# All of Z in two parts, normalization half a round later and in place, in a graph layer with seven relations

### What does this kernel compute?

```python
# x: 16 graphs x 512 nodes x 128; adj: 16 x 512 x 512; W: 7 x (128 + 16) x 128; W_edges: 7 x 16
A_list = [A, A, shifted, A^T, A^T, shifted^T, eye]
HW  = einsum('bnf,rfo->rbno', x, W[:, :128]) + einsum('rd,rdo->ro', W_edges, W[:, 128:])[:, None, None, :]
AHW = einsum('rbnm,rbmo->rbno', stack(A_list), HW)
out = layernorm(x + max(AHW, axis=0) + b)        # over the last axis, eps 1e-5
```

### Which lines change?

- All four chunks of Z are multiplied in two parts (`SPLIT_Z` has 1, 2, 3, 0), so GpSimd makes a fourth remainder of a in each round.
- ScalarE now rounds the row sums straight into `sum_parts` (`round_sums`, after its last `at_hi` and before the rounding of Z); GpSimd only makes their remainder.
- ScalarE now makes variance + eps and the negative mean (`constants`); GpSimd's power and shift for graph g-2 stand at the start of round g, and ScalarE normalizes graph g-2 in two pairs of chunks, around the rounding of Y.
- `t` is doubled, normalized in place and stored from there; the `o` and `sums_hi` tiles are gone. The residual waits for the store of two graphs before.
- ScalarE's order of rounding a changes, and SyncE's store for a graph is issued a round later.

```diff
-WHOLE_Z, SPLIT_Z = (0,), (1, 2, 3)
+SPLIT_Z = (1, 2, 3, 0)
...
-        o = ring("o", 2, [P, C, OUT])
-
-        sums_hi = sb("sums_hi", [P, 2 * C], F32R)
+
+        t = ring("t", 2, [P, C, OUT])
...
                 after(sp, a_lo_done, len(SPLIT_Z) * (g - 3))
-                after(sp, z_mm, g - 2)
                 if g == 3:
+
+                    sp.wait_ge(z_mm, 1)
                     sp.wait_ge(at0_tr, C)
...
-                if g > 0:
-                    store(g - 1)
+                if g > 1:
+                    store(g - 2)
+            store(GRAPHS - 2)
...
+            def round_sums(g):
+
+                n = 2 * C
+                for s in a_hi_done:
+                    act.wait_ge(s, g + 1)
+                act.wait_ge(at_hi_done if g else at0_done, C * max(g, 1))
+                act.wait_ge(pads_done, 5)
+                after(act, sums_tr, g - 1)
+                after(act, parts_done, g - 1)
+                parts = sum_parts[g % 2][:].bitcast(F32R).rearrange("p (b a n) -> p b a n", a=2, n=n)
+                act.activation(parts[:, :, 0, :], sums[g % 2][:].rearrange("p (a n) -> p a n", a=1).to_broadcast([P, 8, n]),
+                               ACT.Copy).then_inc(sums_hi_done, 1)
+
+            def constants(g):
+                act.wait_ge(mean_done, C * (g + 1))
+                after(act, rstd_done, g)
+                act.activation(var_eps[:], mean_var[:, :, 1], ACT.Identity, bias=eps[:, 0:1]).then_inc(var_done, 1)
+                after(act, shift_done, g)
+                act.activation(neg_mean[:], mean_var[:, :, 0], ACT.Copy, scale=-1.0).then_inc(neg_mean_done, 1)
...
             def normalize(g, chunks=range(C)):
                 act.wait_ge(shift_done, g + 1)
-                after(act, stored[g % 2], 32 * (g // 2))
                 for j in chunks:
-                    act.activation(o[g % 2][:, j, :], t[:, j, :], ACT.Identity, bias=shift[:, j:j + 1],
+                    act.activation(t[g % 2][:, j, :], t[g % 2][:, j, :], ACT.Identity, bias=shift[:, j:j + 1],
                                    scale=rstd[:, j:j + 1]).then_inc(o_done, 1)
...
                 for k in OWN:
                     split_at(g, k)
+                round_sums(g)
                 split_z(g)
                 if more:
                     split_xt(g + 1)
+                    round_x(g + 1)
                     if g == 1:
                         split_a(g + 1, 1)
-                    split_a(g + 1, 2)
-                    round_x(g + 1)
                 spread_sums(g, (0, 1))
                 start_max(g)
                 spread_sums(g, (2, 3))
                 if g + 2 < GRAPHS:
                     load_blocks(g + 2)
+                if g > 1:
+                    normalize(g - 2, (0, 1))
+                if more:
+                    split_a(g + 1, 2)
+                split_y(g)
+                if g > 1:
+                    normalize(g - 2, (2, 3))
                 if more:
                     split_a(g + 1, 3)
-                split_y(g)
-                if more:
+                    split_a(g + 1, 0)
                     for k in AHEAD:
                         split_at(g + 1, k)
-                    split_a(g + 1, 0)
-                normalize(g - 1)
+                constants(g - 1)
                 if g + 2 < GRAPHS:
                     split_a(g + 2, 1)
+            normalize(GRAPHS - 2)
             normalize(GRAPHS - 1, LAST_ON_SCALAR)
             for n, j in enumerate(LAST_ON_SCALAR):
                 act.wait_ge(o_done, C * (GRAPHS - 1) + n + 1)
-                act.dma_start(out_chunks_d[GRAPHS - 1][j], o[1][:, j, :]).then_inc(stored_last, 16)
+                act.dma_start(out_chunks_d[GRAPHS - 1][j], t[1][:, j, :]).then_inc(stored_last, 16)
 
         @block.vector
         def _(dve):
...
             def add_residual(g):
                 dve.wait_ge(back_tr, g + 1)
                 dve.wait_ge(xb_done, g + 1)
-                after(dve, o_done, C * g)
-                dve.tensor_tensor(t[:], back_ps[:].rearrange("p (j f) -> p j f", j=C), xb[g % 2][:],
+                after(dve, stored[g % 2], 32 * (g // 2))
+                dve.tensor_tensor(t[g % 2][:], back_ps[:].rearrange("p (j f) -> p j f", j=C), xb[g % 2][:],
                                   ALU.add).then_inc(t_done, 1)
...
             def split_sums(g):
                 n = 2 * C
-                for s in a_hi_done:
-                    pool.wait_ge(s, g + 1)
-                pool.wait_ge(at_hi_done if g else at0_done, C * max(g, 1))
-                after(pool, parts_done, 2 * g)
+                pool.wait_ge(sums_hi_done, g + 1)
                 after(pool, sums_tr, g - 1)
-                pool.tensor_tensor(sums_hi[:], sums[g % 2][:], zeros[:], ALU.add).then_inc(sums_hi_done, 1)
-                pool.wait_ge(sums_hi_done, g + 1)
-
-                parts = sum_parts[g % 2][:].rearrange("p (b a n) -> p b a n", a=2, n=n)
                 remainders = sum_parts[g % 2][:].rearrange("p (r b a n) -> p r b a n", r=4, b=2, a=2)[:, :, 0, 1, :]
                 pool.tensor_tensor(remainders,
                                    sums[g % 2][:].rearrange("p (a n) -> p a n", a=1).to_broadcast([P, 4, n]),
-                                   sums_hi[:].bitcast(F32).rearrange("p (a n) -> p a n", a=1).to_broadcast([P, 4, n]),
+                                   sum_parts[g % 2][:, 0:n].rearrange("p (a n) -> p a n", a=1).to_broadcast([P, 4, n]),
                                    ALU.subtract).then_inc(parts_done, 1)
-                pool.tensor_copy(parts[:, :, 0, :],
-                                 sums_hi[:].bitcast(F32).rearrange("p (a n) -> p a n", a=1).to_broadcast([P, 8, n])
-                                 ).then_inc(parts_done, 1)
...
             def scale_and_shift(g):
-                pool.wait_ge(mean_done, C * (g + 1))
-                after(pool, rstd_done, g)
-                pool.tensor_tensor(var_eps[:], mean_var[:, :, 1], eps[:], ALU.add).then_inc(var_done, 1)
-                after(pool, shift_done, g)
-                pool.tensor_tensor(neg_mean[:], zeros[:, 0:C], mean_var[:, :, 0], ALU.subtract
-                                   ).then_inc(neg_mean_done, 1)
                 after(pool, o_done, C * g)
                 pool.wait_ge(var_done, g + 1)
                 pool.tensor_tensor(rstd[:], var_eps[:], neg_half[:], ALU.pow).then_inc(rstd_done, 1)
...
             split_a(1, 1)
             split_a(1, 2)
             split_a(1, 3)
+            split_a(1, 0)
             pool.wait_ge(bias_in, 48)
             add_bias(0)
             add_bias(1)
 
             for g in range(1, GRAPHS):
-                if 1 < g < GRAPHS - 1:
-                    split_a(g + 1, 1)
+
+                if g > 1:
+                    scale_and_shift(g - 2)
                 split_sums(g)
                 for k in SPLIT_Y_GPSIMD:
                     split_at(g, k)
-                if g == 1:
-                    split_a(g + 1, 1)
                 if g + 1 < GRAPHS:
                     split_x(g + 1)
-                scale_and_shift(g - 1)
-                if g + 1 < GRAPHS:
+                    split_a(g + 1, 1)
                     split_a(g + 1, 2)
+                    add_bias(g + 1)
                     split_a(g + 1, 3)
-                    add_bias(g + 1)
+                    split_a(g + 1, 0)
+            scale_and_shift(GRAPHS - 2)
 
             g = GRAPHS - 1
...
                 for n, j in enumerate(SPLIT_Z):
                     pe.wait_ge(a_lo_done, len(SPLIT_Z) * (g - 1) + n + 1)
-                    product(z_ps[:], x_parts(g, j), (a_hi[g % 2][:, j, :], a_lo[g % 2][:, n, :]), n == 0, False)
-                for j in WHOLE_Z:
-                    op = pe.matmul(z_ps[:], xs[g % 3][:, j, :], a[g % 3][:, j, :], start=False, stop=j == WHOLE_Z[-1])
+                    op = product(z_ps[:], x_parts(g, j), (a_hi[g % 2][:, j, :], a_lo[g % 2][:, n, :]), n == 0,
+                                 j == SPLIT_Z[-1])
                 op.then_inc(z_mm, 1)
```

More of the change, by code:

```diff
@@ L120, in graph_layer @@
         best_by_chunk = sb("best_by_chunk", [P, NODES])
-        t = sb("t", [P, C, OUT])
         stats = sb("stats", [P, C, 6])
@@ L268, in load_x @@
                 after(sp, xb_done, g - 2)
-                after(sp, z_mm, g - 2)
+                if g == 3:
+                    sp.wait_ge(z_mm, 1)
                 if g in (3, 4):
@@ L278, in store @@
                     if g == 0:
-                        sp.dma_start(out0_d[e * 64:(e + 1) * 64], o[0][e * 64:(e + 1) * 64]).then_inc(stored[0], 16)
+                        sp.dma_start(out0_d[e * 64:(e + 1) * 64], t[0][e * 64:(e + 1) * 64]).then_inc(stored[0], 16)
                     else:
-                        sp.dma_start(out_d[g][e], o[g % 2][e:P:2]).then_inc(stored[g % 2], 16)
+                        sp.dma_start(out_d[g][e], t[g % 2][e:P:2]).then_inc(stored[g % 2], 16)
             sp.dma_start(xs[0][0:64], x0_d[0:64]).then_inc(x_in[0], 16)
@@ L300, in _ @@
                     load_x(g + 3)
```

(21 more changed lines are left out.)

### What does the profiler show before the change?

The page is one execution under the profiler, slowest core; times in us unless marked ns, Lnnn a source line. Parts: engine busy times, 40 slices in busy tenths (PEclk is TensorE's granted clock), DMA queues, the critical chain, the costliest instruction groups (busy, mean ns, idle before and its releaser), DMA issues. The chain is left out here.

```text
span 224.0 us, 3920 instructions
## 1 busy us (share of the span) xinstructions
PE 208.2 (93%) x945; PEld 152.7 (68%) x945; DVE 187.6 (84%) x401; ACT 171.6 (77%) x463; POOL 175.0 (78%) x226
## 2 busy tenths in 40 slices
PE   6499898997999999999999999999999999999960
PEld 2266675765777777777777777787777777777740
DVE  3103587997999999999999999999999999999782
ACT  2435949885889899898889898988988888978421
POOL 3005668999698998989898989999897989896802
PEclk9999999999999999999999999999999999999995
DMA  5999999999999999999999999999999994101011
GB/s 169 278 169 227 278 235 202 196 208 210 252 233 233 272 231 275 211 197 226 206 238 199 235 200 244 185 230 202 220 233 186 213 193 94 50 0 47 1 47 47
DMA packets 59989, 42.37 MB, mean 189 GB/s; under 512 B 2688, under 2 KB 51712, under 8 KB 59968
## 3 DMA queue, kind: packets, MB, share of 16 engines
q1 hardware_dynamic: 42880, 32.71, 68.6%
q10 hardware_dynamic: 16960, 9.18, 23.0%
q0 software_dynamic: 128, 0.26, 0.5%
HBM read 37.94 MB, written 4.19 MB: 188 GB/s over the span
## 5 line engine op out<-in xcount | busy, mean ns | idle before, releaser
L620 POOL TENSOR_TENSOR a_lo<-a,a_hi 128x512 fp32r<-128x512 f32 x45 | 57.7, 1297 | 3.0 <-ACT a_hi L325 3.0
L333 ACT ACTIVATE at_hi<-at 128x512 fp32r<-128x512 f32 x60 | 37.3, 624 | 13.0 <-DVE at L453 13.0
L325 ACT ACTIVATE a_hi<-a 128x512 fp32r<-128x512 f32 x64 | 40.0, 627 | 5.2 <-DMA a<-in_adj_dram 4.7
L453 DVE STREAM_TRANSPOSE at<-blocks 128x512 f32<-128x512 f32 x60 | 39.3, 694 | 1.4 <-DMA blocks<-in_adj_dram 1.4
L626 POOL TENSOR_TENSOR at_lo<-at,at_hi 128x512 fp32r<-128x512 f32 x30 | 38.4, 1301 | 0.0
L488 DVE TENSOR_TENSOR best<-rel_ps,best 128x512 f32<-128x512 f32 x47 | 32.2, 686 | 3.2
L384 ACT ACTIVATE o<-t,shift,rstd 128x128 f32<-128x128 f32 x62 | 25.5, 483 | 5.2 <-POOL shift L715 5.2
L485 DVE SCALAR_TENSOR_TENSOR best<-rel_ps,c_col,best 128x512 f32<-128x512 f32 x32 | 24.0, 750 | 5.7 <-PE rel_ps L752 3.7
L750 PE MATMUL y_ps<-at_hi,x_hi 128*128 128x512 f32 x58 | 23.9, 412 | 0.3 <-DVE at_lo L459 0.3
L369 ACT ACTIVATE sum_rows<-z_ps,masks 128x128 fp32r<-128x128 f32 x64 | 20.7, 388 | 3.0 <-PE z_ps L746 2.1
L752 PE MATMUL y_ps<-at_hi,x_lo 128*128 128x512 f32 x58 | 22.8, 392 | 0.0
(11 more groups left out here) (123 smaller groups left out, 507.5 us busy)
## 6 DMA issues: line engine op xcount, KB each, us to landing
a<-in_adj_dram SPq DMA_DIRECT2D x29, 512.0 KB, 8.2
blocks<-in_adj_dram SPq DMA_DIRECT2D x30, 256.0 KB, 9.3
blocks<-in_adj_dram ACTq DMA_DIRECT2D x30, 256.0 KB, 10.5
xs<-in_x_dram SPq DMA_DIRECT2D x31, 128.0 KB, 9.7
out_dram<-o SPq DMA_DIRECT2D x30, 128.0 KB, 4.1
a<-in_adj_dram ACTq DMA_DIRECT2D x2, 256.0 KB, 6.6
a<-in_adj_dram SPq DMA_DIRECT2D x2, 256.0 KB, 7.2
a<-in_adj_dram ACTq DMA_DIRECT2D x1, 512.0 KB, 11.5
```

The lines of the kernel that those rows point to most:

```text
L325: act.activation(a_hi[g % 2][:, j, :], a[g % 3][:, j, :], ACT.Copy, accum_out=sums[g % 2][:, j:j + 1]).then_inc(a_hi_done[j], 1)
L333: act.activation(at_hi[g % 2][:, k, :], at[g % 2][:, k, :], ACT.Copy, accum_out=sums[g % 2][:, C + k:C + k + 1]).then_inc(at_hi_done, 1)
L453: dve.transpose(at[g % 2][:, k, :], blocks[g % 3][:].rearrange("p i (h k e) -> p k i h e", k=C, e=2)[:, k]).then_inc(at_tr, 1)
L620: pool.tensor_tensor(a_lo[g % 2][:, SPLIT_Z.index(j), :], a[g % 3][:, j, :], a_hi[g % 2][:, j, :].bitcast(F32), ALU.subtract).then_inc(a_l ...
```

### How fast was the old version?

| | before |
|---|---|
| median of 3 runs | 224.35 us (223.06 to 224.92) |
| the profiled execution | 225.77 us, its span 224.0 us |
| busy: TensorE (PE) | 208.2 us, 93% |
| busy: VectorE (DVE) | 187.6 us, 84% |
| busy: ScalarE (ACT) | 171.6 us, 77% |
| busy: GpSimd (POOL) | 175.0 us, 78% |
| granted TensorE clock, mean | 0.988 |
| one large remainder on GpSimd (a_lo, 128x512) | 1297 ns, 45 of them |
| rounding of a on ScalarE (a_hi, 128x512) | 627 ns, 64 of them |

### What was predicted before the run?

TensorE was taken to set the pace (12.18 us a round), VectorE close behind. Its 0.17 us gain and a new wait of 0.1 to 0.3 us came to about zero a round: likeliest 224.0 us, between 221.3 and 227.5.

### Did it help?

Run time went up by 7.9%.

| | before | after |
|---|---|---|
| median | 224.63 us (4 runs, 223.06 to 225.85) | 241.59 us (4 runs, 240.58 to 245.68) |
| the profiled execution | 225.77 us, span 224.0 us | 240.58 us, span 238.8 us |

The ratio of after to before is 1.079, with a 95% interval of 1.072 to 1.086: 17 us slower. Ratios in this document leave disturbed executions out; medians do not.

A forecast was written before the change was run, and what follows sets the result against it.

The forecast's parts named there:

- the sum: Per round: TensorE's gain of 0.17 us against a new TensorE wait of 0.1 to 0.3 us, about zero.
- the wait for a store: VectorE's residual waits for the store of two graphs before, issued behind the loads; not counted in the round's total.
- the rounding of the sums: On ScalarE, right before the rounding of Z: estimated at 0.3 us, making VectorE 0.2 to 0.3 us later.
- the case on the other side: Residual waiting for the store, plus a full GpSimd: 0.25 us a round, 228 us; slower by over 1%: chance 0.29.
- 0.1 to 0.15 us of slack: Part of the 0.26 us between the end of VectorE's maxima and TensorE's outer sums, taken as able to absorb delay.
- The 0.17 us that TensorE gains on a round: Chunk of Z in two parts takes 0.69 us against 0.86 whole; 2.6 us over 15 rounds, alone giving 221.8 us.
- just fits: GpSimd, with another large remainder and four fewer small operations, runs at about 11.8 us of 12 a round.
- Its power and shift: GpSimd's two operations were to fall into the 0.80 us in which it waited for ScalarE.
- an eighth remainder: The large remainder added to GpSimd in each round, about 1.28 us.
- VectorE's remainders get quicker while GpSimd makes its power, but then wait: VectorE's remainders speed up while GpSimd is at its power, then wait for the rounding of Z; no separate size given.

### Why was the prediction wrong?

Measured were 241.6 us against 224.6 before; forecast were 224.0, with 221.3 to 227.5 as range. The step that failed is that the sum put the wait for a store at nothing; a second one, the rounding of the sums, was put too small.

**The main cause: VectorE waited for a store, TensorE for VectorE, and the clock fell.** The residual tile is normalized in place and stored from there, and with two tiles the residual of a graph must wait for the store of two graphs before. That store was issued behind a round's loads and landed after 5.4 us in the median and 8.2 at most; the first graph's, for which the longest wait was, took up to 8.4. VectorE waited in five rounds, 6.5 us in all, and TensorE stood idle in them for about 6.9 us more than in others. Behind the two longest waits (3.0 and 1.75 us) TensorE's granted clock fell, to 0.50 in one stretch, and its matmuls started every 0.43 us instead of every 0.23, for another 4.5 us. With a third tile alone the kernel took 230.6 us instead of 241.6: these are about 11 of the 17 us. With two tiles and the store merely issued ahead of the loads it took 229.5 us (1.012 of before), and the median landing fell to 2.9 us. The prediction named this wait, but as the case on the other side, left out of the sum, at 0.25 us a round and together with a full GpSimd. It is no even cost per round: most rounds pay nothing, a few pay up to 3 us, and the low clock adds nearly as much again to those. Before the change a store needed 4.1 us in the median and up to 9.4, and nobody waited for it, since its tile was written again only 22 us later (stored from 118.9 on, written from 141.6 on). In the new order the last half of a store is issued at about 123.6 and the residual is due at 131.4, under 8 us later. That time, held against the maximum of 9.4, was the number to look for.

**The rounding of the sums on ScalarE, put at 0.3 us with 0.1 to 0.15 us of slack behind it.** The place was right, the size was not. The operation takes 0.26 us, but ScalarE first stood idle for 0.32 us until its own accumulator read had landed, so Z was rounded about 0.55 us later. VectorE waited 0.70 us in an ordinary round, and TensorE lost time twice: 0.30 us at its transpose of the sums, which the prediction did not look at, and 0.28 ahead of the outer sums. The round grew from 12.18 to 12.57 us, where the sum had it unchanged. The sum was also too low by its own terms: TensorE 0.17 us earlier, VectorE 0.2 to 0.3 later and a slack of 0.1 to 0.15 leave a wait of 0.22 to 0.37 us, and not of 0.1 to 0.3. Even that gives a round only 0.05 to 0.2 us more, against nearly 0.4 measured. Putting this rounding behind that of Z, on top of the third tile, brought the kernel from 230.6 to 224.2 us: 6.5 us. By itself, with two tiles, it gave 233.6 us in the median, between 229.5 and 242.0, since what the stores cost varied from run to run.

**The 0.17 us that TensorE gains on a round: right, but not reached.** With both losses mended the kernel was at 224.2 us beside 224.7 before, and the round at 12.18 us again. GpSimd, forecast as "just fits" with 11.8 us of work a round, was busy for 11.7 us of such a round and did not fit. Its power and shift did fall into its wait, but its eight large operations (the prediction calls the new one an eighth remainder; it is the seventh, beside the addition of x and bias) stand in a ring with the rounding of the sums. TensorE came to wait for the fourth remainder of a, which put its next two matmuls back by 0.18 us a round. With GpSimd relieved of most of its addition of x and bias (the output is then not the reference's), the round was 12.01 us and the kernel took 222.3 us, 0.988 of before, as much as the prediction gave for this gain alone (221.8 of 224.35 us). In the change as made, a full GpSimd was not the cause: with one remainder less for it (chunk 0 whole again) the kernel took 244.1 us.

**VectorE's remainders get quicker while GpSimd makes its power, but then wait:** right in the size, not in what stood beside them. Two of them took 1.25 us where they had taken 1.54, and the time went into the wait of 0.70 us. But at that time (from 128.84 on) GpSimd had already ended its power and shift (128.0) and was idle for 2.34 us; before, the first of the two had run beside GpSimd's last remainder of a.

### What carries over to other kernels?

- When a buffer's next use comes to depend on a transfer, hold the longest landing in the trace against the time left, not the median; and look at what is issued on the queue ahead of it. Issuing the store before the loads was worth as much here as a third buffer.
- A stall of TensorE is to be priced together with the slow stretch that can follow it; here 6.9 us of waits brought 4.5 us more, all of it behind the two longest.
- A small operation on the path costs its wait too: waiting for an accumulator read on the same engine added 0.32 us to an operation of 0.26 us, and a swap with the operation behind it took both off the path.

### What did the hardware show that was not expected?

- ScalarE waited 0.32 us for the result of its own accumulator read, in each of 15 rounds (5.0 us in all). With another operation of 0.6 us between the two, that wait is gone from the list of waits.
- After a single idle stretch of 3.3 us of TensorE, 6 us followed with a granted clock of 0.50, at full load. In the round with a wait of TensorE of 1.56 us no such stretch followed; in the one with 2.00 us a shorter one did (0.69 over 3.4 us).
